# The gate matmuls of h in fp32 from h itself, in four array tiles of 32 columns, instead of fp16 parts

## The chip, the cores and the metric

The kernel runs on one core of one Trainium2 chip. The metric is the device time of the execution in microseconds. TensorE is called PE here (PEld is its weight loads), VectorE DVE, ScalarE ACT, GpSimd POOL and SyncE SP, as in the profile.

## The reference, cut to what matters

x is 32 sequences of 256 tokens with 256 channels, fp32. Two layers stand one behind the other, each added to its input. The first is a conditioned MLP, in which each sequence has its own low-rank (rank 8) adapters; they are made from `cond_1024` and four large weights. The second is a recurrence over the 256 tokens, which starts from `cond_1024` as h:

```python
mid = gelu(x @ base_down + adapter(x))
z   = x + x + mid @ base_up.T + adapter(mid)        # input of the second layer
leak = 1.0 - alpha
def step(h, z_t):
    gate = sigmoid(h @ Wh.T + z_t @ Wz.T + b)
    h_new = tanh(h * leak + gate * z_t)
    return h_new, h_new
out = z + hs                                        # for every token
```

`h @ Wh.T` is 32 x 256 by 256 x 256, in every one of the 256 steps, each of which needs the h of the step before.

## The kernel before, in words

Channels lie on the partitions, in two halves (c for an output or state half, k for the contracted half, m for the half that a matmul writes). The tokens are cut into 16 blocks (n) of TB = 16 steps (s); a block's 16 x 32 tokens are the 512 columns of a PSUM bank. A prologue of some 43 us loads the weights, makes the adapters and prepares blocks 0 and 1. Then all engines run the same double loop over n and s. In each step they do the work of the recurrence and one piece of *side work*: the MLP and the products of z for the next block (called mid in the code) and the block after it (front). The order on each engine is written out by hand.

PE (`@block.tensor`), for each s: `step(n, s)`, then `side_work(s, n)`. The gate's pre-activation of a whole block is gathered in `pre_gate[n % 2][m]`: bias, then the products of z (side work of the block before), and in each step the products of h into the 32 columns of that step. In `step`, `gate_h` (L456 on) issues nine fp16 products and one in fp32: Wh is kept as two fp16 parts (`wh_part[:, 0]` and `[:, 1]`, made in the prologue by three DVE instructions at L901 to L903), and h as `h_hi` and `h_lo`. hi x both parts and lo x the first part stand for the whole product, but for gate 0 and k=1, which is one fp32 product from `h_all`. The order follows the arrival of the parts: `h_hi` of half 0 (4 matmuls), `h_all` of half 1 (fp32, gate 0), `h_lo` of half 0 (closes gate 0, then gate 1), `h_hi` and `h_lo` of half 1 (closes gate 1). An fp32 matmul is two load-matmul pairs in the profile, an fp16 one is a single pair.

Side work of PE in a middle block: s=0 `project_hid` (line L278, array tiles of 32 columns) and a 384-column product, s=6 `project_x` (L278) and another such product, s=3, 5, 10, 13 adapters (L341, four fp32 rows of 256 columns), s=8, 9, 11, 12 one product with the base weight (L303, two fp32 rows of 512 columns), the others products in rounded fp32 parts (L303). `project` writes four tiles at a time: sequence group j goes to partitions 32j to 32j+31 by `tile_position=(0, 32j)`. Where there is no side work left, `keep_busy` issues three 512-column products whose result nobody reads (all of block 15, and s = 8, 9, 11 and 14 of block 14).

ACT (`@block.scalar`), for each s: `gate_tanh` (L634; waits for `gate_ready[c]`, which PE's closing matmul and DVE's leak raise), `early_side_work`, `state_tanh`, which writes h_hi (L642 and L645, fp16) and h_all (L643, fp32) from the same PSUM columns, then `side_work`.

DVE (`@block.vector`), for each s: `scan` (L779, two; each is h x leak + gate x z by one scan over pairs, and waits for ACT's gate), `side_work`, `rest_of_h` (L788, two: h_lo = h_all - h_hi), `leak` (L770, two: h x leak + z into PSUM for the next scan). `mask_piece` (L734) spreads a projection over the adapters' columns; in s=0 and s=1 it takes what `project_hid` of s=0 made.

Of the kernel before, what the change touches and what calls it, by code (L numbers as in the profile page):

```python
# [5 lines left out]
F32 = mybir.dt.float32  # L6
I32 = mybir.dt.int32
BF16 = mybir.dt.bfloat16
F16 = mybir.dt.float16
F32R = mybir.dt.float32r  # L10
ACT = mybir.ActivationFunctionType
ALU = mybir.AluOpType
AX = mybir.AxisListType

P = 128
# [12 lines left out]
def build(nc, x, cond, small, Wt, up, down_in, w1_in, W2, b, out):  # L28
    B, D = cond.shape
    C = D // P  # L30
    R = 8
    TB = 512 // B
# [9 lines left out]
    NQ = BG // QB  # L42
    assert C == 2 and G == 2 and NBLK >= 6

    with ExitStack() as ctx:
        def sb(name, shape, dt=F32):
            return ctx.enter_context(nc.sbuf_tensor(name, shape, dt))
# [4 lines left out]
        def sem(name):  # L52
            return ctx.enter_context(nc.semaphore(name))


        pre_gate = [[bank(f"pre_gate{p}{m}") for m in range(C)] for p in range(2)]
# [7 lines left out]
        ident = sb("ident", [P, P])  # L64
        mask = sb("mask", [P, NQ, QB])
        wT = sb("wT", [P, 2 * C, D])
        wh_rest = sb("wh_rest", [P, C, D])
        wh_part = sb("wh_part", [P, 2, C, D], F16)
        down = sb("down", [P, C, D])
        upT = sb("upT", [P, C, D])  # L70
        up_hi, up_lo = (sb(f"up_{w}", [P, C, D], F32R) for w in ("hi", "lo"))
# [43 lines left out]
        h_all = sb("h_all", [P, 2, C, TB, B])  # L115
        yT = sb("yT", [P, C, TOK])


        h_hi = sb("h_hi", [P, C, B], F16)
        h_lo = sb("h_lo", [P, C, B], F16)  # L120

        s_cond_in, s_small, s_b, s_w, s_up, s_down, s_w1 = (sem(n) for n in (
            "cond_landed", "small_landed", "b_landed", "w_landed", "up_landed", "down_landed", "w1_landed"))
        s_w2 = [[sem(f"w2_landed{i}{k}") for k in range(C)] for i in range(4)]
# [32 lines left out]
        gate_out = sem("gate_out")  # L157
        bias_set = sem("bias_set")
        pre_made = sem("pre_made")
        hi_made, h_made, lo_made = sem("hi_made"), sem("h_made"), sem("lo_made")  # L160

        LAST = NBLK - 1

# [105 lines left out]
        def _(pe):  # L269
# [180 lines left out]
            def step(n, s):  # L450
                t = TB * n + s
                if t == 0:
                    return
                before, last = ((t - 1) // TB) % 2, (t - 1) % TB

                def gate_h(m, weights, h, stop=False):  # L456
                    return pe.matmul(pre_gate[n % 2][m][:, s * B:(s + 1) * B], weights[:, m * P:(m + 1) * P], h,  # L457
                                     start=False, stop=stop, skip_group_check=True)

                pe.wait_ge(hi_made, 2 * (t - 1) + 1)
                for m in range(C):
                    for w in range(2):
                        gate_h(m, wh_part[:, w, 0, :], h_hi[:, 0, :])
                pe.wait_ge(h_made, 2 * t)
                gate_h(0, wT[:, 1, :], h_all[:, before, 1, last, :])
                pe.wait_ge(lo_made, 2 * (t - 1) + 1)
                gate_h(0, wh_part[:, 0, 0, :], h_lo[:, 0, :], stop=True).then_inc(gate_ready[0], 1)
                gate_h(1, wh_part[:, 0, 0, :], h_lo[:, 0, :])  # L470
                pe.wait_ge(hi_made, 2 * t)
                for w in range(2):
                    gate_h(1, wh_part[:, w, 1, :], h_hi[:, 1, :])
                pe.wait_ge(lo_made, 2 * t)
                gate_h(1, wh_part[:, 0, 1, :], h_lo[:, 1, :], stop=True).then_inc(gate_ready[1], 1)

            pe.wait_ge(s_ident, 2)

# [107 lines left out]
                    if k == 0:  # L586
                        mm.then_inc(gate_ready[m], 1)

            pe.wait_ge(s_parts, 3)
            for n in range(NBLK):  # L590
                for s in range(TB):
                    step(n, s)
# [4 lines left out]
        def _(act):  # L597
# [39 lines left out]
            def state_tanh(n, s):  # L637

                for c in range(C):
                    act.wait_ge(pre_made, 2 * (TB * n + s) + c + 1)  # L640
                    if c == 0:
                        act.activation(h_hi[:, c, :], pre[c][:, :, 1], ACT.Tanh, scale=0.5).then_inc(hi_made, 1)  # L642
                    act.activation(h_all[:, n % 2, c, s, :], pre[c][:, :, 1], ACT.Tanh, scale=0.5).then_inc(h_made, 1)  # L643
                    if c == 1:
                        act.activation(h_hi[:, c, :], pre[c][:, :, 1], ACT.Tanh, scale=0.5).then_inc(hi_made, 1)  # L645

            def early_side_work(s, n):
                front, mid = n + 2 < NBLK, n + 1 < NBLK
# [81 lines left out]
        def _(dve):  # L730
            def mask_piece(n, made, masked, dst, bnk, g, c0=0):

                dve.wait_ge(made, n + 1)
                dve.tensor_tensor(dst[:, g, :, :, :],  # L734
                                  bnk[:, c0 + g * TB * QB:c0 + (g + 1) * TB * QB]
                                  .rearrange("p (s o b) -> p s o b", s=TB, o=1).broadcast_to([P, TB, NQ, QB]),
                                  mask[:, :, :].rearrange("p (o j) b -> p o j b", o=1)
                                  .broadcast_to([P, TB, NQ, QB]), ALU.mult).then_inc(masked, 1)
# [29 lines left out]
            def leak_h(c, state, n, s):  # L768

                dve.scalar_tensor_tensor(gl[c][:, :, 1], state, leak_col[:, c:c + 1],  # L770
                                         zp[:, n % 2, c, s, :, 1], ALU.mult, ALU.add).then_inc(gate_ready[c], 1)
# [9 lines left out]
                                           gl[c].rearrange("p b j -> p (b j)"),  # L781
                                           0.0, ALU.mult, ALU.add).then_inc(pre_made, 1)

            def rest_of_h(n, s):
                t = TB * n + s
                for c in range(C):
                    dve.wait_ge(h_made if c == 0 else hi_made, 2 * t + c + 1)
                    dve.tensor_tensor(h_lo[:, c, :], h_all[:, n % 2, c, s, :], h_hi[:, c, :],  # L788
                                      ALU.subtract).then_inc(lo_made, 1)

            def leak(n, s):
                if s == TB - 1:
                    dve.wait_ge(z_made, 4 * (n + 2))
                for c in range(C):
                    leak_h(c, h_all[:, n % 2, c, s, :], *((n, s + 1) if s < TB - 1 else (n + 1, 0)))

            def side_work(s, n):
                front, mid = n + 2 < NBLK, n + 1 < NBLK
                if mid and s in (0, 1):
                    mask_piece(n + 1, v_made, v_masked, v_sb, mlp[0], s)  # L800
                if mid and s in (2, 3) and (n > 0 or (1, s - 2) not in FIRST_LO):
                    hid_lo_piece(n + 1, 1, s - 2)
                if mid and s in (4, 5):
                    z_piece(n + 1, 1, s - 4)
                if mid and s in (6, 7):
                    z_piece(n + 1, 0, s - 6)
                if front and s in (8, 9):
                    mask_piece(n + 2, u_made, u_masked, u_sb, mlp[1], s - 8)
                if mid and s in (10, 11):
                    z_lo_piece(n + 1, 1, s - 10)  # L810
                if mid and s in (12, 13):
                    z_lo_piece(n + 1, 0, s - 12)
                if front and s in (14, 15):
                    hid_lo_piece(n + 2, 0, s - 14)
                if not mid and s in (9, 10):
                    y_piece(s - 9, *TAIL[0])
                if not mid and s in (13, 14):
                    y_piece(s - 13, *TAIL[1])
# [3 lines left out]
            def link(ins):  # L822

                chain[0] += 1
                ins.then_inc(s_dve, 1)
                dve.wait_ge(s_dve, chain[0])
# [32 lines left out]
            def add_bias2(i, bnk):  # L859
                dve.wait_ge(s_wturn, i + 1)  # L860
                for rh in range(2):
                    r0 = 4 * rh
                    dve.tensor_tensor(
                        adapt[:, QS[i], :, :, r0:r0 + 4],
                        bnk[:, :].rearrange("p (r c h b) -> p c h b r", r=4, c=C, h=2)[:, :, rh],
                        biasT[:, QS[i], :, r0:r0 + 4].rearrange("p c (o r) -> p c o r", o=1)
                        .broadcast_to([P, C, B, 4]), ALU.add).then_inc(s_adapt, 1)
# [29 lines left out]
            for g in range(G):  # L897
                mask_piece(1, u_made, u_masked, u_sb, pre_bank[1], g, G * TB * QB)
            add_bias2(2, pre_gate[0][1])
            dve.wait_ge(s_scaled, 2)  # L900
            link(dve.tensor_copy(wh_part[:, 0, :, :], wT[:, 0:C, :]))  # L901
            link(dve.tensor_tensor(wh_rest[:, :, :], wT[:, 0:C, :], wh_part[:, 0, :, :], ALU.subtract))
            dve.tensor_copy(wh_part[:, 1, :, :], wh_rest[:, :, :]).then_inc(s_parts, 1)  # L903
            for g in range(G):
                mask_piece(0, v_made, v_masked, v_sb, pre_bank[1], g)
            add_bias2(3, pre_bank[0])
            for hi, lo, full in ((up_hi, up_lo, upT[:, :, :]), (wz_hi, wz_lo, wT[:, C:2 * C, :])):
                link(dve.tensor_copy(hi[:, :, :], full))
                dve.tensor_tensor(lo[:, :, :], full, hi[:, :, :].bitcast(F32), ALU.subtract).then_inc(s_parts, 1)
# [12 lines left out]
            for n in range(NBLK):  # L922
                for s in range(TB):
                    scan(n, s)
                    side_work(s, n)
                    if n < LAST or s < TB - 1:
                        rest_of_h(n, s)
                        leak(n, s)
            for c in range(C):
                y_piece(c, *TAIL[2])  # L930

# [43 lines left out]
```

## Time and profile before

| | us |
|---|---|
| median of 3 runs (421.45 to 421.73) | 421.49 |
| the profiled execution, its own time | 421.7 |
| its span, first to last instruction | 420.0 |
| PE busy | 410.7 (98%) |
| PE weight loads busy | 301.5 (72%) |
| DVE busy | 365.1 (87%) |
| ACT busy | 289.8 (69%) |
| chain that ended last: PE | 82% |

The span is shorter than the execution's time by what lies around the program. Matmuls are pipelined, so that PE's busy time counts a matmul from its start to its modelled end, and most of these overlap the next one: 98% doesn't say that PE could not do more. The granted TensorE clock is at its full level in all 40 slices of the page.

### The profile page before, as it was taken

The page shows a single profiled execution, that of the slowest core. Times are in us where ns is not written, and L with a number is a line of the kernel's source. Part 1 is how long each engine was busy: PE and PEld are TensorE (multiplying, and loading weights), DVE is VectorE, ACT ScalarE, POOL GpSimd, SP SyncE. Part 2 cuts the span into 40 slices and gives each one's busy share as a digit, 9 for nine tenths or more (in the row PEclk, how much of TensorE's full clock was granted, in tenths as well). Part 3 has the DMA queues.
Part 4 walks back from the last instruction along what each step waited for, and adds up shares of the span by engine and source line. Part 5 has one row for each costly group of instructions (what it writes and reads, how often), then busy time and mean ns, then how long its engine had stood idle before and what let it go on. Part 6 is the DMA issues. An engine that isn't in the chain of part 4 may idle for free.

```text
span 420.0 us, 13718 instructions
## 1 busy us (share of the span) xinstructions
PE 410.7 (98%) x4838; PEld 301.5 (72%) x4838; DVE 365.1 (87%) x1834; ACT 289.8 (69%) x1796; POOL 27.9 (7%) x39
## 2 busy tenths in 40 slices
PE   6989999999999999999999999999999999999997
PEld 3446877777786868777776868687777868686664
DVE  3445889999999999999999999999999999999886
ACT  2123587777777777777777777777777777777554
POOL 2000001010100001010100001010101000010000
PEclk9999999999999999999999999999999999999999
DMA  7980127342443636352423436362424345160301
GB/s 265 423 349 2 52 68 174 99 83 61 106 73 102 102 102 101 103 91 68 103 48 117 88 102 102 101 103 98 75 57 116 64 108 96 52 102 2 48 5 51
DMA packets 11451, 42.67 MB, mean 102 GB/s; under 512 B 1491, under 2 KB 2166, under 8 KB 10358
## 3 DMA queue, kind: packets, MB, share of 16 engines
q0 software_dynamic: 4176, 15.21, 22.6%
q1 hardware_dynamic: 7200, 26.58, 18.2%
q8 instruction: 38, 0.62, 0.6%
q14 instruction: 31, 0.25, 0.2%
q10 hardware_dynamic: 6, 0.00, 0.0%
HBM read 18.19 MB, written 23.59 MB: 99 GB/s over the span
## 4 chain that ended last, share of the span: by engine, by line
PE 82%; DVE 7%; DMA 4%; ACT 3%; SPq 2%; issue 1%; DVEq 0%; ACTq 0%
PE pre_gate L457 26%; PE mlp L303 25%; PE mlp L341 14%; PE pre_gate L303 12%; DMA w<-in_W 4%; PE mlp L278 4%; DVE pre L779 3%; DVE h_lo L788 2%; ACT pre L634 1%; DVE pre L770 1%; SPq L195 1%; ACT h_hi L642 1%; ACT z_hi L613 0%; PE pre_gate L341 0%; ACT h_all L643 0%
## 5 line engine op out<-in xcount | busy, mean ns | idle before, releaser
L779 DVE TENSOR_TENSOR_SCAN pre<-zp,pre 128x64 f32<-128x64 f32 x512 | 121.3, 283 | 25.9 <-ACT pre L634 4.1
L457 PEld LDWEIGHTS pre_gate<-h_hi,wh_part 128*128 128x128 f16 x1530 | 78.5, 96 | 77.3 <-ACT h_hi L642 72.7
L457 PE MATMUL pre_gate<-h_hi,wh_part 128*128 128x32 f16 x1530 | 117.7, 178 | 1.0 <-ACT h_hi L642 1.0
L634 ACT ACTIVATE pre<-pre_gate 128x32 f32<-128x32 f32 x512 | 85.7, 182 | 47.7 <-DVE pre L770 33.4
L770 DVE SCALAR_TENSOR_TENSOR pre<-h_all,leak_col,zp 128x32 f32<-128x32 f32 x510 | 106.1, 253 | 0.0
L457 PE MATMUL pre_gate<-h_all,wT 128*128 128x32 f32 x510 | 102.7, 284 | 0.0
L788 DVE TENSOR_TENSOR h_lo<-h_all,h_hi 128x32 f16<-128x32 f32 x510 | 80.5, 186 | 2.8 <-ACT h_all L643 2.8
L642 ACT ACTIVATE h_hi<-pre 128x32 f16<-128x32 f32 x256 | 50.5, 197 | 46.7 <-DVE pre L779 46.6
L457 PEld LDWEIGHTS pre_gate<-h_all,wT 128*128 128x128 f32 x510 | 75.9, 188 | 0.3
L643 ACT ACTIVATE h_all<-pre 128x32 f32<-128x32 f32 x512 | 72.3, 195 | 0.0
L457 PE MATMUL pre_gate<-h_lo,wh_part 128*128 128x32 f16 x765 | 71.7, 178 | 0.0
L303 PE MATMUL mlp<-xT,down 128*128 128x512 f32 x120 | 68.3, 654 | 2.2 <-DMA xT<-in_x 2.2
L457 PEld LDWEIGHTS pre_gate<-h_lo,wh_part 128*128 128x128 f16 x765 | 63.8, 113 | 0.4
L303 PE MATMUL mlp<-hid_hi,up_hi 128*128 128x512 f32 (+1 forms) x150 | 50.2, 378 | 0.0
L645 ACT ACTIVATE h_hi<-pre 128x32 f16<-128x32 f32 x256 | 49.7, 194 | 0.0
L341 PE MATMUL mlp<-v_sb,a1T 128*128 128x256 f32 x128 | 35.3, 399 | 0.0
L341 PE MATMUL mlp<-u_sb,b2T 128*128 128x256 f32 x120 | 33.1, 399 | 0.0
L257 POOL DMA_DIRECT2D out<-z_lo x14 | 12.0, 856 | 314.3 <-DVE z_lo L764 251.5
L303 PEld LDWEIGHTS mlp<-hid_hi,up_hi 128*128 128x128 f32 x150 | 26.6, 188 | 3.6
L303 PE MATMUL mlp<-hid_hi,up_lo 128*128 128x512 f32 (+1 forms) x75 | 28.2, 376 | 0.0
L613 ACT ACTIVATE z_hi<-zp 128x256 fp32r<-128x256 f32 x60 | 26.1, 435 | 1.8
L742 DVE SCALAR_TENSOR_TENSOR zp<-xT,mlp 128x256 f32<-128x256 f32 x64 | 25.9, 408 | 1.3 <-PE mlp L341 1.3
(125 smaller groups left out, 483.1 us busy)
## 6 DMA issues: line engine op xcount, KB each, us to landing
xT<-in_x SPq DMA_DIRECT2D x16, 512.0 KB, 4.1
w<-in_W SPq DMA_DIRECT2D x8, 1024.0 KB, 15.2
out<-h_all POOLq DMA_DIRECT2D x15, 512.0 KB, 5.5
out<-z_hi SPq DMA_DIRECT2D x14, 512.0 KB, 4.9
out<-z_lo POOLq DMA_DIRECT2D x14, 512.0 KB, 5.3
wT<-in_Wt SPq DMA_DIRECT2D x1, 512.0 KB, 11.0
out<-yT SPq DMA_DIRECT2D x1, 512.0 KB, 2.9
down<-in_down SPq DMA_DIRECT2D x1, 256.0 KB, 2.8
```

The costliest lines, as they stand in the source:

```text
L303: return pe.matmul(out_cols, weights[:, k, m * P:(m + 1) * P], src, start=start, stop=stop, skip_group_check=True)
L341: mm = pe.matmul(by_batch(bank[:, :])[:, :, g * BG:(g + 1) * BG], rows[:, g, m * P:(m + 1) * P], src[:, g, :, :, :].rearrange("p s j b -> ...
L457: return pe.matmul(pre_gate[n % 2][m][:, s * B:(s + 1) * B], weights[:, m * P:(m + 1) * P], h, start=False, stop=stop, skip_group_check=True)
L613: act.activation(z_hi[:, m, half_of(half)], zp[:, n % 2, m, half * SH:(half + 1) * SH, :, 1].rearrange("p s b -> p (s b)"), ACT.Copy).then ...
L634: act.activation(gl[c][:, :, 0], pre_gate[n % 2][c][:, s * B:(s + 1) * B], ACT.Tanh, scale=gate_scale).then_inc(gate_out, 1)
L642: act.activation(h_hi[:, c, :], pre[c][:, :, 1], ACT.Tanh, scale=0.5).then_inc(hi_made, 1)
L643: act.activation(h_all[:, n % 2, c, s, :], pre[c][:, :, 1], ACT.Tanh, scale=0.5).then_inc(h_made, 1)
L645: act.activation(h_hi[:, c, :], pre[c][:, :, 1], ACT.Tanh, scale=0.5).then_inc(hi_made, 1)
L742: dve.scalar_tensor_tensor(zp[:, n % 2, m, half * SH:(half + 1) * SH, :, 1].rearrange("p s b -> p (s b)"), xT[:, n % 2, m, half_of(half)], ...
L770: dve.scalar_tensor_tensor(gl[c][:, :, 1], state, leak_col[:, c:c + 1], zp[:, n % 2, c, s, :, 1], ALU.mult, ALU.add).then_inc(gate_ready[c ...
L779: dve.tensor_tensor_scan(pre[c].rearrange("p b j -> p (b j)"), zp[:, n % 2, c, s, :, :].rearrange("p b j -> p (b j)"), gl[c].rearrange("p ...
L788: dve.tensor_tensor(h_lo[:, c, :], h_all[:, n % 2, c, s, :], h_hi[:, c, :], ALU.subtract).then_inc(lo_made, 1)
```

## The change

All products of h are taken in fp32 from `h_all` and `wT`. Each of the four (gate m, half k) is issued as four matmuls with 32 weight columns and 32 moving columns, on four array tiles side by side, with the result in four groups of 32 partitions. `h_hi`, `h_lo`, `wh_part` and `wh_rest` are gone, with the instructions that made them: two h_hi tanh on ACT and two subtractions on DVE in each step, three DVE instructions in the prologue. PE waits for h_all of half 0, issues both gates of k=0, waits for h_all of half 1, and issues both gates of k=1. DVE's leak waits for h_all half by half. The first mask piece of s=0 moves behind the leak.

```diff
@@ block.tensor, step @@
-                def gate_h(m, weights, h, stop=False):
-                    return pe.matmul(pre_gate[n % 2][m][:, s * B:(s + 1) * B], weights[:, m * P:(m + 1) * P], h,
-                                     start=False, stop=stop, skip_group_check=True)
-                pe.wait_ge(hi_made, 2 * (t - 1) + 1)
-                for m in range(C):
-                    for w in range(2):
-                        gate_h(m, wh_part[:, w, 0, :], h_hi[:, 0, :])
+                def gate_h(m, k, stop=False):
+                    for j in range(NQ):
+                        rows = slice(j * P // NQ, (j + 1) * P // NQ)
+                        mm = pe.matmul(pre_gate[n % 2][m][rows, s * B:(s + 1) * B],
+                                       wT[:, k, m * P + j * P // NQ:m * P + (j + 1) * P // NQ],
+                                       h_all[:, before, k, last, :], start=False, stop=stop, skip_group_check=True,
+                                       tile_position=(0, j * P // NQ))
+                    return mm
+                pe.wait_ge(h_made, 2 * (t - 1) + 1)
+                gate_h(0, 0)
+                gate_h(1, 0)
                 pe.wait_ge(h_made, 2 * t)
-                gate_h(0, wT[:, 1, :], h_all[:, before, 1, last, :])
-                pe.wait_ge(lo_made, 2 * (t - 1) + 1)
-                gate_h(0, wh_part[:, 0, 0, :], h_lo[:, 0, :], stop=True).then_inc(gate_ready[0], 1)
-                gate_h(1, wh_part[:, 0, 0, :], h_lo[:, 0, :])
-                pe.wait_ge(hi_made, 2 * t)
-                for w in range(2):
-                    gate_h(1, wh_part[:, w, 1, :], h_hi[:, 1, :])
-                pe.wait_ge(lo_made, 2 * t)
-                gate_h(1, wh_part[:, 0, 1, :], h_lo[:, 1, :], stop=True).then_inc(gate_ready[1], 1)
+                gate_h(0, 1, stop=True).then_inc(gate_ready[0], 1)
+                gate_h(1, 1, stop=True).then_inc(gate_ready[1], 1)
@@ block.scalar, state_tanh @@
-                    if c == 0:
-                        act.activation(h_hi[:, c, :], pre[c][:, :, 1], ACT.Tanh, scale=0.5).then_inc(hi_made, 1)
                     act.activation(h_all[:, n % 2, c, s, :], pre[c][:, :, 1], ACT.Tanh, scale=0.5).then_inc(h_made, 1)
-                    if c == 1:
-                        act.activation(h_hi[:, c, :], pre[c][:, :, 1], ACT.Tanh, scale=0.5).then_inc(hi_made, 1)
@@ block.vector @@
-            def rest_of_h(n, s):
-                t = TB * n + s
-                for c in range(C):
-                    dve.wait_ge(h_made if c == 0 else hi_made, 2 * t + c + 1)
-                    dve.tensor_tensor(h_lo[:, c, :], h_all[:, n % 2, c, s, :], h_hi[:, c, :],
-                                      ALU.subtract).then_inc(lo_made, 1)
             def leak(n, s):
...
                 for c in range(C):
+                    dve.wait_ge(h_made, 2 * (TB * n + s) + c + 1)
                     leak_h(c, h_all[:, n % 2, c, s, :], *((n, s + 1) if s < TB - 1 else (n + 1, 0)))
...
-                if mid and s in (0, 1):
-                    mask_piece(n + 1, v_made, v_masked, v_sb, mlp[0], s)
+                if mid and s == 1:
+                    mask_piece(n + 1, v_made, v_masked, v_sb, mlp[0], 1)
...
-            dve.wait_ge(s_scaled, 2)
-            link(dve.tensor_copy(wh_part[:, 0, :, :], wT[:, 0:C, :]))
-            link(dve.tensor_tensor(wh_rest[:, :, :], wT[:, 0:C, :], wh_part[:, 0, :, :], ALU.subtract))
-            dve.tensor_copy(wh_part[:, 1, :, :], wh_rest[:, :, :]).then_inc(s_parts, 1)
...
+            dve.wait_ge(s_scaled, 2)
...
                     scan(n, s)
                     side_work(s, n)
                     if n < LAST or s < TB - 1:
-                        rest_of_h(n, s)
                         leak(n, s)
+                    if n < LAST and s == 0:
+                        mask_piece(n + 1, v_made, v_masked, v_sb, mlp[0], 0)
```

## Rows read from the trace of the kernel before

**Rows 1.** The page: busy time by engine, and the chain that ended last by engine.

```profile
PE 410.7 (98%) x4838; PEld 301.5 (72%) x4838; DVE 365.1 (87%) x1834; ACT 289.8 (69%) x1796; POOL 27.9 (7%) x39
...
PE 82%; DVE 7%; DMA 4%; ACT 3%; SPq 2%; issue 1%; DVEq 0%; ACTq 0%
```

**Rows 2.** Timeline, last block: start us, extent us, engine, line, xcount [idle before].

```profile
412.01 0.47 DVE L779 TENSOR_TENSOR_SCAN pre<-zp,pre 128x64 f32<-128x64 f32 x2
...
412.43 0.28 ACT L643 ACTIVATE h_all<-pre 128x32 f32<-128x32 f32 x2
...
412.66 0.37 DVE L788 TENSOR_TENSOR h_lo<-h_all,h_hi 128x32 f16<-128x32 f32 x2 [0.17 <-ACT h_all L643]
...
412.77 0.41 PE L457 MATMUL pre_gate<-h_all,wT 128*128 128x32 f32 x2
...
413.01 0.20 PE L457 MATMUL pre_gate<-h_lo,wh_part 128*128 128x32 f16 x2
...
413.23 0.34 ACT L634 ACTIVATE pre<-pre_gate 128x32 f32<-128x32 f32 x2 [0.43 <-DVE pre L770]
413.45 0.30 DVE L779 TENSOR_TENSOR_SCAN pre<-zp,pre 128x64 f32<-128x64 f32 x1
```

**Rows 3.** Waits, whole span: who waited <- for whom: us in total, times, longest.

```profile
PEld pre_gate L457 <- ACT h_hi L642: 72.7, 210, 0.7
...
ACT pre L634 <- DVE pre L770: 33.4, 101, 3.1
```

**Rows 4.** Timeline of PE, a middle step with a base product.

```profile
201.38 0.59 PE L303 MATMUL mlp<-xT,down 128*128 128x512 f32 x1
201.81 0.26 PE L457 MATMUL pre_gate<-h_hi,wh_part 128*128 128x32 f16 x4
...
202.31 1.10 PE L303 MATMUL mlp<-xT,down 128*128 128x512 f32 x2
203.25 0.20 PE L457 MATMUL pre_gate<-h_hi,wh_part 128*128 128x32 f16 x2
```

**Rows 5.** The chain in order of time, one block: start us, us, engine, tile, line, xcount.

```profile
208.32 0.58 PE mlp L278 x32
...
209.85 1.07 PE mlp L303 x5
...
228.63 1.03 PE pre_gate L303 x4
...
231.60 0.58 PE mlp L278 x32
```

**Rows 6.** The chain in block 14.

```profile
388.29 0.23 DVE h_lo L788 x2
```

**Rows 7.** Groups of instructions: shapes, xcount | busy us, mean ns | idle before.

```profile
L278 PE MATMUL mlp<-hid,adapt 128*32 128x64 f32 x480 | 9.8, 222 | 0.0
```

**Rows 8.** Timeline of PE at a projection: three windows that begin with it.

```profile
208.25 0.26 PE L278 MATMUL mlp<-hid,adapt 128*32 128x64 f32 x4
...
208.25 0.32 PE L278 MATMUL mlp<-hid,adapt 128*32 128x64 f32 x8
...
208.25 0.65 PE L278 MATMUL mlp<-hid,adapt 128*32 128x64 f32 x32
...
208.84 0.45 PE L303 MATMUL mlp<-hid_hi,up_hi 128*128 128x384 f32 x1
```

**Rows 9.** Timeline of PE in the prologue: full-array fp32 matmuls of 32 columns.

```profile
39.15 0.97 PE L578 MATMUL pre_gate<-small_sb,wT 128*128 128x32 f32 x8
```

**Rows 10.** Timeline of PE in the prologue: full array, tiles, full array.

```profile
13.40 1.88 PE L303 MATMUL pre_gate<-xT,down 128*128 128x512 f32 x4
15.21 1.92 PE L503 MATMUL pre_gate<-w,hidT 128*32 128x512 f32 x16
17.07 1.13 PE L303 MATMUL pre_gate<-xT,down 128*128 128x512 f32 x2
```

**Rows 11.** Timeline of DVE in the prologue, behind the casts.

```profile
34.18 0.76 DVE L863 TENSOR_TENSOR adapt<-pre,small_sb 128x256 f32<-128x256 f32 x2 [1.00 <-PE pre L511]
```

More of the change, by code:

```diff
@@ L8 @@
 BF16 = mybir.dt.bfloat16
-F16 = mybir.dt.float16
 F32R = mybir.dt.float32r
@@ L66, in build @@
         wT = sb("wT", [P, 2 * C, D])
-        wh_rest = sb("wh_rest", [P, C, D])
-        wh_part = sb("wh_part", [P, 2, C, D], F16)
         down = sb("down", [P, C, D])
@@ L116, in build @@
         yT = sb("yT", [P, C, TOK])
-        h_hi = sb("h_hi", [P, C, B], F16)
-        h_lo = sb("h_lo", [P, C, B], F16)
         s_cond_in, s_small, s_b, s_w, s_up, s_down, s_w1 = (sem(n) for n in (
@@ L159, in build @@
         pre_made = sem("pre_made")
-        hi_made, h_made, lo_made = sem("hi_made"), sem("h_made"), sem("lo_made")
+        h_made = sem("h_made")
         LAST = NBLK - 1
@@ L587, in _ @@
                         mm.then_inc(gate_ready[m], 1)
-            pe.wait_ge(s_parts, 3)
+            pe.wait_ge(s_parts, 2)
             for n in range(NBLK):
```

## The prediction

> **What bounds the kernel now.** Start with the page: TensorE (PE) is busy 98% of the span, and the chain that ended last is 82% PE [rows 1]. That invites "fewer PE instructions, less time", so look at one step of the recurrence. In the last block, where PE has only filler (`keep_busy`), scan follows scan 1.44 us apart, 412.01 to 413.45 [rows 2]. The loop is: scan of c=0 starts at 412.01, ScalarE has both h_all at 412.71 (412.43 + 0.28), PE starts the fp32 gate matmul of k=1 at 412.77, the closing h_lo matmul of gate 0 at 413.01, ScalarE takes the gate at 413.23, the next scan starts at 413.45. VectorE (DVE) runs a second loop of the same length beside it: h_lo from 412.66, then the leak, then the same gate tanh. The table of waits names both: PE's loads wait on h_hi and the gate tanh on DVE's leak [rows 3]. In a middle block the period is again 1.44 (gate from 201.81, next from 203.25), but there PE is also full: 0.50 us of gate, and then a base product of two 512-column fp32 matmuls for 0.94, up to the next gate [rows 4]. So three limits coincide at 1.44: latency, DVE, PE. A gain needs all three to fall. A block takes 23.29 us (208.32 to 231.60 in the chain) [rows 5].
>
> **What the change does to the two loops.** DVE loses two h_lo subtractions a step. In block 14's chain they take 0.23 of 1.44 us [rows 6], so DVE's loop falls to 1.21. ScalarE no longer makes h_hi; but h_all(1) waits for the scan of c=1, which ends at 412.48, and is not held up by h_hi today, so it is again there at 412.71 and PE starts k=1 at 412.77 [rows 2]. What comes after it shortens: gate 0 is then closed by two groups of four tile matmuls. The last starts g + 0.02 after the first (g, the pace of a group, is worked out below: 0.03), lasts about 0.19 (the 64-column tile matmul lasts 0.222 [rows 7]; 32 columns fewer in two passes take off 0.03, by the pace of 0.056 for 64), and ScalarE starts 0.045 later, as it does today after the f16 matmul of 0.18 that starts at 413.01. That is 412.77 + 0.05 + 0.19 + 0.05 = 413.06 where it is 413.23 now. Latency loop: 1.44 - 0.17 = 1.27 us. The mask piece moved behind the leak at s=0 needs no extra wait: DVE then has leaks to about 0.91 after the scan, adds 0.32, and is free at 1.24, under 1.27. Without that slack it would cost what it overruns, tens of ns in 15 steps.
>
> **What it does to PE.** Removed: nine f16 and two fp32 load-matmul pairs, 0.47 to 0.50 us of gate a step. Added: sixteen tile matmuls, each in two instructions as every fp32 matmul here (480 rows for 15 x 16 tile matmuls [rows 7]), so 32 pairs of 32 columns. No row has this shape. The nearest is `project`: the same 128x32 fp32 weights, 64 moving columns. From 208.25 on a short window shows 4 matmuls, a longer one 8 that end 0.06 later, and all 32 end 0.65 after the start: (0.65 - 0.26)/7 = 0.056 a group of four [rows 8]. So four tiles run at once. The next full-array matmul starts 0.585 after the first tile (208.84 - 208.25): 8 x 0.056 is 0.448, and 0.137 is fixed: about 0.024 for first weights that nothing hides, 0.020 of stagger and 0.093 for leaving tile mode. Gate of the new kernel: 0.137 + 8g.
>
> Bounds of g. Half the columns at the pace of the row gives 0.028; the 128x32x128 fp32 matmuls run at (0.97 - 0.28 - 0.03)/6 = 0.11 for 128 weight columns [rows 9], a quarter of it 0.028, and with a fixed 2 to 5 ns that does not shrink, 0.029 to 0.032. The other end is 0.056: nothing gets faster with fewer columns, because loads or the issue of 8 instructions a group set the pace. I take g = 0.030, nearest to both quotients, because the four-at-a-time bursts of the row show engines waiting for a stream to end and not for instructions. Gate: 0.377 us.
>
> Entering tile mode costs too. Four full 512-column matmuls from 13.40 last 1.88, so with 0.59 for the last [rows 4] they are (1.88 - 0.59)/3 = 0.43 apart, yet the first tile matmul starts at 15.21: 1.81 - 3 x 0.43 = 0.52 after the last, 0.093 more than another full one would [rows 4, 10]. And the first full matmul after tiles holds the next one up 0.54 (1.13 - 0.59) against 0.51 now (1.10 - 0.59): 0.02 more. A side piece therefore costs 0.115 more. Step with a base product: 0.94 + 0.115 + 0.377 = 1.43, against 1.44. The faster gate is nearly eaten by two mode switches in each step.
>
> **The sum.** A middle block has 14 steps whose side work uses the full array. Their pieces in the chain run from 1.07 at 209.85 over eleven of 0.95 to 0.97 to two of 1.03, the first of them at 228.63 [rows 5], 13.66 together; a base piece is 0.95 there and 0.94 by the timeline, so 0.01 comes off each: 13.54. Plus 14 x (0.115 + 0.377) is 20.43. In the two `project` steps (s=0, s=6) tiles follow tiles: 0.137 + 8 x 0.030 + 8 x 0.056 + 0.45 at most, the whole duration of the 384-column piece [rows 8], is 1.27, no more than the latency: 2 x 1.27. Block: 22.97 against 23.29, -0.32; thirteen blocks (1 to 13) -4.2. Block 14: its first half like the others (-0.4), its last eight steps with fillers or two pieces go to 1.27 (-1.4): -1.8. Block 15: 15 steps from 1.44 to 1.27, -2.5; PE with gate, two switches and three fillers is about as long there, a tie, and I let the latency decide. Block 0 carries extra z products on the full array and gains only in its `project` step, and the end loses the h_hi ahead of the last h_all (0.09): -0.3. The three casts of the recurrent weight before the loop bring nothing: soon after them DVE waits 1.00 us for PE's turn of the last adapter anyway, and PE does not wait for DVE there [rows 11]. Sum -8.8 on the profiled execution, whose own time is 421.7 (span 420.0 and 1.7 around it), 0.2 above the median of the runs: 421.5 - 8.8 = 412.7 us.
>
> One ns of g is worth 8 ns a step in 14 steps of 14 blocks, 1.5 us. The change breaks even at g near 0.036.
>
> **Rivals.** (a) Tile weights are not loaded ahead, or pace does not fall with columns: g = 0.056. Gate 0.585, base step 0.94 + 0.115 + 0.585 = 1.64. Block 13.54 + 14 x 0.70 + 2 x 1.41 = 26.2, +2.9; with thirteen of them, +1.2 for block 14's first half and 2 for the rest, +40: 462 us. Against it: at 64 columns load (0.028) and stream (0.056) do overlap, since a group takes 0.056 and not 0.08. For it: only the first group, which ends 0.26 after its start where 0.222 and 0.020 of stagger make 0.24: its own load is in the open [rows 7, 8]. The Trainium skill, "TensorE: Matmul & The Clock Gate", section "The mechanism", has weight loads overlap running matmuls only if the row group differs, and column tiles share theirs; by that rule g would be 0.028 + 0.028, this same rival, and the 64-column row speaks against it.
> (b) The same on a smaller scale: g of 0.036 to 0.045 because 64 instructions a step are more than PE's queue takes in at that pace. The `project` row proves only 0.007 us an instruction; 0.030 a group needs 0.004. At 0.040: 412.7 + 15 = 428 us. For it: never shown for a long run; against it: PE lags behind h by some 0.2 us in the full steps, so instructions can be taken in ahead. It turns slower at 0.036.
> (c) The switches vanish behind the waits for h: then every step is at the latency, 1.27. 255 steps by 0.17 are 43 us: about 378 us. Against it: in the full steps nothing is idle, and both switches stand in rows. Partly true (a switch of 0.07 instead of 0.093), 14 x 14 x 0.045 is 9 us: 404.
> (d) The latencies hold and nothing is gained: a wait I have priced at zero (the first k=0 matmul queued behind side work, with gate tanh, scan and state tanh behind it) restores 1.44: 421 us.
>
> **Chances.** Forecast, g from 0.028 to 0.035: 0.62. Partly or wholly (c): 0.08. (d), within 0.2% of before: 0.05. (b) at or over break-even: 0.17; (a): 0.08. About 0.2% is what a measurement of this kernel can tell from no change. Faster 0.70, same 0.05, slower 0.25. Range 404 (half-hidden switches) to 428 (g of 0.040); the likeliest case alone is 410 to 419.
>
> **What would show it.** Gate matmuls of L457 in bursts of four with burst after burst 0.03 apart (right) or 0.056 (rival a); 0.09 more between the last side matmul and the first tile, and 0.12 from the last tile to the next side matmul; scans 1.27 apart in the last block and 1.43 in middle steps with base products, 1.27 at s=0; no h_lo on DVE, and DVE's gap before the scan grown by about 0.2. The prediction is wrong if the last block's steps stay at 1.44 or the middle steps leave 1.40 to 1.48.

## The result and the profile after

The changed kernel takes 426.39 us (median of 4 runs, 425.29 to 427.35) where the kernel before takes 421.54: ratio 1.0114, 95% interval 1.0087 to 1.0141. It is slower by 4.9 us; I had forecast faster, 412.7. First four lines from the page of the changed kernel: busy times, granted clock in 40 slices, the instruction queue (packets, MB, share of 16 engines) and the chain:

```profile
PE 407.7 (96%) x10192; PEld 261.4 (61%) x10193; DVE 303.4 (71%) x1321; ACT 250.7 (59%) x1284; POOL 28.0 (7%) x39
...
PEclk9999999899999999999999999999999999999999
...
q8 instruction: 80, 1.31, 1.3%
...
PE 89%; DMA 5%; issue 2%; SPq 1%; DVE 1%; ACT 1%; DVEq 0%; ACTq 0%
```

DVE has lost 62 us of work and ACT 39, as the change promises [rows 1]. PE has 10192 matmuls instead of 4838 and is no busier. The line to stop at is the least conspicuous one, the instruction queue q8: 80 packets and 1.31 MB, where the page of before has this:

```profile
q8 instruction: 38, 0.62, 0.6%
```

1.31 MB for PE's 20,500 instructions is 64 bytes each: q8 brings PE its program, 16 KB (256 instructions) at a time. In every trace here the number of its packets is that of PE's instructions divided by 256 and rounded down: 38, 48, 80 or 104. The change doubled that traffic.

Next, step lengths, scan to scan. In blocks 9 to 13, where PE never stands still for long, a block takes 23.09 to 23.10 us against 23.29 before [rows 5], and the last block steps at 1.307 instead of 1.438. But in blocks 1 to 6, 8 and 14 single steps take 1.6 to 3.6 us. The chain of the changed kernel over one of them (start us, us, engine, tile, line, xcount):

```profile
72.44 0.39 PE pre_gate L453 x32
72.83 1.06 PE mlp L334 x4
73.89 0.39 PE pre_gate L453 x32
74.28 1.07 PE mlp L296 x4
75.35 0.30 PE pre_gate L453 x18
75.66 1.89 issue
77.55 0.33 PE pre_gate L453 x11
77.87 1.08 PE mlp L334 x4
```

A regular step is 0.39 of gate and 1.06 of side work. In the third gate shown PE stops after 18 of 32 matmuls and stands 1.89 us on "issue": the profile shows no semaphore, data or engine that it waits for. The timeline of PE at this place (start us, extent us; in brackets the idle time before):

```profile
75.28 0.38 PE L453 MATMUL pre_gate<-h_all,wT 128*32 128x32 f32 x18
77.55 0.33 PE L453 MATMUL pre_gate<-h_all,wT 128*32 128x32 f32 x14 [1.89 <-issue]
```

What the DMA queues of the changed kernel did then is in two windows of the DMA view, 69.5 to 75.1 and 75.1 to 76.5 us (queue, kind: packets, MB, share of 16 engines; in the line of the store: count, KB, us to landing):

```profile
q0 software_dynamic: 257, 0.97, 102.9%
...
out<-h_all POOLq DMA_DIRECT2D x1, 512.0 KB, 10.2
...
q0 software_dynamic: 17, 0.02, 9.1%
q8 instruction: 1, 0.02, 4.1%
```

For 5.6 us GpSimd's accumulating stores (z's low part, then h, one behind the other) hold all 16 engines, and q8 moves nothing. Its next 16 KB start only at 75.3, when the stores are through but for a thin rest (seven packets of 4 KB, one behind the other, from 76.2 to 78.5). PE resumes at 77.55, 1.3 us after that packet has ended. The fetch before had started at 67.7: a distance of 7.6 us where nearly three quarters of them are 3.3 to 5.3 apart. The view of who waited for whom sums it up for the whole run (us in total, times, longest): 6.6 us for matmuls of the gate, 9.1 for their loads, 1.3 for a side product:

```profile
PEld pre_gate L453 <- issue: 9.1, 12, 2.0
...
PE pre_gate L453 <- issue: 6.6, 6, 1.9
...
PE mlp L296 <- issue: 1.3, 1, 1.3
```

The kernel before has no such line for its gate. In the same window, 69.5 to 75.1, it has the same stores and one fetch:

```profile
q0 software_dynamic: 248, 0.88, 83.9%
q8 instruction: 1, 0.02, 1.1%
```

That PE waits there for its program can be read from where it stops. Count PE's instructions in the order of their starts, its sequencer's own among them. Where PE goes on after its six stops of over 0.5 us, 2240, 3264, 4544, 5824, 7104 and 18624 instructions stand before: 192 above a multiple of 256 each time, the same border of a 16 KB packet. Between the prologue and the last matmul the same holds for all 68 stops of over 0.5 us in the traces of the changed kernel and of seven kernels below (192 or, where the trace has one record more, 193), and each ends 1.2 to 1.6 us after a packet of q8 has landed.

The stop has a second cost. First the stretch from 78.8 to 82.2 (us; busy us and instructions of PE, PEld, DVE, ACT and POOL; granted clock, DMA share, GB/s), then two gates of the chain, one in this stretch and one behind it:

```profile
78.80:82.20 3.40, 3.40 (x100) 2.75 (x100) 1.92 (x11) 1.93 (x9) 0.00 (x0) 0.50 0.01 2
```

```profile
81.02 0.59 PE pre_gate L453 x32
...
82.91 0.39 PE pre_gate L453 x32
```

The granted clock is 0.50 there, the lower of its two levels (1.2 GHz), after PE had stood still from 75.66 to 77.55. It is the 8 in the clock line of the page. The three steps that it touches (s=5 to 7 of block 1) take 1.65, 2.06 and 1.74 us, where they take 1.45, 1.38 and 1.38 in the kernel without stops (further down): 1.25 us. The five other stops, of 0.6 to 1.5 us, are followed by no fall of the clock.

### The profile page after: what moved, and what is told of

It is laid out like the page before. It is cut to its first block, busy times and chain, and to the rows that moved or that the text cites. A ratio compares the mean times of both kernels' runs of the same rounds, so it can differ in the third digit from the quotient of the medians.

```text
span 425.1 us, 23417 instructions
## 1 busy us (share of the span) xinstructions
PE 407.7 (96%) x10192; PEld 261.4 (61%) x10193; DVE 303.4 (71%) x1321; ACT 250.7 (59%) x1284; POOL 28.0 (7%) x39
## 3 DMA queue, kind: packets, MB, share of 16 engines
q8 instruction: 80, 1.31, 1.3%
## 4 chain that ended last, share of the span: by engine, by line
PE 89%; DMA 5%; issue 2%; SPq 1%; DVE 1%; ACT 1%; DVEq 0%; ACTq 0%
PE mlp L296 32%; PE pre_gate L453 24%; PE mlp L334 15%; PE pre_gate L296 13%; DMA w<-in_W 5%; PE mlp L271 3%; DVE pre L764 1%; SPq L188 1%; PE pre_gate L334 0%; ACT pre L623 0%; ACT h_all L630 0%; PE pre_gate L492 0%; PE pre L492 0%; SPq L177 0%; PE pre_gate L567 0%
## 5 line engine op out<-in xcount | busy, mean ns | idle before, releaser
L453 PEld LDWEIGHTS pre_gate<-h_all,wT 128*32 128x32 f32 x8160 | 91.9, 112 | 113.3 <-ACT h_all L630 104.2
L630 ACT ACTIVATE h_all<-pre 128x32 f32<-128x32 f32 x512 | 96.2, 198 | 61.3 <-DVE pre L764 61.0
L453 PE MATMUL pre_gate<-h_all,wT 128*32 128x32 f32 x8160 | 121.2, 200 | 7.5 <-issue 6.6
L296 PE MATMUL pre_gate<-z_hi,wz_hi 128*128 128x512 f32 (+2 forms) x75 | 27.3, 430 | 0.2 <-ACT z_hi L602 0.2
L592 ACT ACTIVATE hid<-mlp 128x256 f32<-128x256 f32 x60 | 22.7, 381 | 5.4 <-PE mlp L334 5.4
L743 DVE TENSOR_TENSOR hid_lo<-hid,hid_hi 128x256 fp32r<-128x256 f32 x60 | 24.4, 407 | 1.9 <-ACT hid_hi L595 1.7
L296 PE MATMUL mlp<-hid_lo,up_hi 128*128 128x512 f32 x60 | 25.3, 422 | 0.0
L749 DVE TENSOR_TENSOR z_lo<-zp,z_hi 128x256 fp32r<-128x256 f32 x60 | 24.4, 406 | 0.0
L334 PEld LDWEIGHTS mlp<-v_sb,a1T 128*128 128x128 f32 x128 | 21.8, 189 | 2.9
L616 ACT ACTIVATE pre_gate<-b_col 128x256 f32<-128x256 f32 x60 | 22.9, 381 | 0.0
```

Of the source, the lines that this page charges most:

```text
L296: return pe.matmul(out_cols, weights[:, k, m * P:(m + 1) * P], src, start=start, stop=stop, skip_group_check=True)
L334: mm = pe.matmul(by_batch(bank[:, :])[:, :, g * BG:(g + 1) * BG], rows[:, g, m * P:(m + 1) * P], src[:, g, :, :, :].rearrange("p s j b -> ...
L453: mm = pe.matmul(pre_gate[n % 2][m][rows, s * B:(s + 1) * B], wT[:, k, m * P + j * P // NQ:m * P + (j + 1) * P // NQ], h_all[:, before, k, ...
L616: act.activation(pre_gate[n % 2][m][:, half_of(half)], b_col[:, m:m + 1].broadcast_to([P, HALF]), ACT.Copy).then_inc(bias_set, 1)
L743: dve.tensor_tensor(hid_lo[:, m, half_of(half)], hid[:, m, half_of(half)], hid_hi[:, m, half_of(half)].bitcast(F32), ALU.subtract).then_in ...
L749: dve.tensor_tensor(z_lo[:, m, half_of(half)], zp[:, n % 2, m, half * SH:(half + 1) * SH, :, 1].rearrange("p s b -> p (s b)"), z_hi[:, m, ...
```

## The experiments

All times below are medians; the ratios are to the kernel before, timed beside each on the same chip.

**Is it the stores?** In this kernel GpSimd's loop over the blocks is gone, with the waits for it on ACT, DVE and SyncE; its output lacks h in blocks 0 to 14 and z's low part in blocks 1 to 14:

```diff
-                    pool.dma_start(out[n + 1], z_lo[...], accum_op=ALU.add).then_inc(z_added, 16)
...
-                pool.dma_start(out[n], h_all[...], accum_op=ALU.add).then_inc(h_added[n % 2], 16)
```

> The changed kernel without GpSimd's accumulating stores (z's low part and h are not added to the output; nothing waits for them). Theory A (PE's instruction fetches, 16 KB each and twice as many as before, queue behind the 6 us in which these two stores hold all 16 DMA engines, and PE runs dry in the middle of a gate): the steps of 1.5 to 3.6 us in blocks 1 to 8 and 14 go back to 1.44 and the like, 11 us are gained, about 415 us; longest distance between two fetches under 6 us. Rival B (PE's instructions are fetched too slowly whatever the DMA engines do): the long steps stay, about 426 us.

418.15 us, ratio 0.9912 (0.9888 to 0.9936): 8 us came back. Theory A holds for those; B falls. But two steps of 3.0 and 2.2 us were left in the middle blocks, at s=12 of blocks 5 and 6, which A had not allowed. Chain of this kernel over the first of them, and its DMA view from 173 to 178 us:

```profile
177.76 0.38 PE pre_gate L434 x29
178.13 1.37 issue
179.50 0.25 PE pre_gate L434 x3
```

```profile
q1 hardware_dynamic: 288, 1.05, 72.1%
q8 instruction: 1, 0.02, 1.1%
```

The same stop, behind SyncE's two transfers (x in, z's high part out: 288 packets back to back). So it doesn't take an accumulating store: transfers of another kind and queue bring a stop too.

**Is it the sum of two stores?**

```diff
-                pool.wait_ge(h_made, 2 * TB * (n + 1))
+                pool.wait_ge(h_made, 2 * TB * (n + 1) + 6)
```

> The changed kernel, all work kept; GpSimd only waits for three more steps before it issues the accumulating store of h, so that it no longer follows the one of z's low part directly. Theory A (a fetch is late because the two stores together hold the DMA engines for 6 us): each alone holds them for 3 us, no fetch comes over 5.5 us late, no step over 1.53 us behind block 0, 415 us, faster than the kernel before by 1.5%. Rival B (fetch too slow by itself) and rival C (the time of a store does not matter, each of them alone already delays a fetch too long): 422 to 427 us with long steps left.

432.18 us, ratio 1.0237 (1.0211 to 1.0264): slower than the unmodified change. My theory in its first form fell, rival C held. Two bursts do more harm here than one of twice the length. That they give twice as many occasions to meet a fetch would explain it, but is argued, not shown. Chain of this kernel over one of its eight stops of over 0.5 us:

```profile
96.36 0.20 PE pre_gate L453 x8
96.56 1.36 issue
97.92 0.40 PE pre_gate L453 x24
```

The kernel before with the same later store shows that this store itself is harmless.

> The kernel before the change with the same later store of h. Theory A: it fetches half as many instructions and has no long steps to lose, 421.5 us within 0.2%. If the later store helps by another way than the fetches (less contention for the data DMAs, for instance), this kernel gains too.

421.72 us, ratio 0.9991 (0.9978 to 1.0004): nothing.

**Cut the transfers.** Each 512 KB transfer of the loop becomes four of 32 partitions, one a step, with h's count as the clock; the semaphores that counted 16 a transfer count 64.

```diff
+                for i in range(4):
+                    pool.wait_ge(h_made, 2 * (TB * (n + 1) + 3 + i))
+                    pool.dma_start(out[n][32 * i:32 * i + 32, :], h_all[32 * i:32 * i + 32, n % 2, :, :, :]
+                                   .rearrange("p c s b -> p (c s b)"), accum_op=ALU.add).then_inc(h_added[n % 2], 16)
```

(z's low part likewise at steps 15 to 18, its high part at 8 to 11, x at 11 to 14.)

> The changed kernel with each of a block's four 512 KB transfers (z's high part out, x in, z's low part added, h added) cut into four of 32 partitions, issued one a step over the block's 16 steps. Theory A2 (one undivided burst of 3 to 6 us on the 16 DMA engines is enough to make a 16 KB instruction fetch too late for PE's doubled demand; in this kernel no burst is longer than about 1 us): no step over 1.53 us behind block 0, 23.10 us a block, 415 to 416 us, 1.3% faster than the kernel before. Rival B (fetches are too slow or badly timed by themselves): long steps remain, 420 us or more. Rival D (more and smaller DMAs crowd the fetches more often): as many long steps as before, over 425 us.

416.07 us, ratio 0.9866 (0.9845 to 0.9886), span 414.0. No block from 1 to 13 takes more than 23.11, no step in them more than 1.53. The chain over the same place as in the changed kernel has no stop:

```profile
73.80 0.39 PE pre_gate L470 x32
74.19 1.07 PE mlp L313 x4
75.26 0.39 PE pre_gate L470 x32
75.65 1.06 PE mlp L351 x4
76.71 0.39 PE pre_gate L470 x32
```

The spans differ by 425.1 - 414.0 = 11.1 us, and block by block (the changed kernel against this one) 3.4, 1.4, 1.7, 1.2, 1.6, 0.6, 0.1 and 0.3 us in blocks 1 to 8 and 0.8 in block 14 make up the same 11.1. Of these, 7.9 us are PE's waits on "issue" in the table above and 1.25 the lower clock in block 1; the rest lies around the stops and isn't split further. This version computes everything and beats both kernels.

> The kernel before the change with the same cut transfers. Theory A2: no fetch of it is ever late enough to matter, so 421.5 us within 0.3%. If it gains as much as the changed kernel does, the cut transfers help by something else than the fetches.

421.69 us, ratio 0.9999 (0.9989 to 1.0008). Cutting does nothing for a program that needs 16 KB every 10 us. So the 10 us are the price of doubled instructions together with long transfers, of neither alone.

**Only GpSimd's two cut:**

> The changed kernel with GpSimd's two accumulating stores of a block cut into four parts each, one a step, and SyncE's two transfers (x in, z's high part out) left whole and back to back, a burst of some 4 us over step 7 to 9. By theory A2 this burst alone still makes a fetch late in some blocks, as in the kernel without the accumulating stores (four long steps, 2.9 us): 418 us. If only the slow accumulating transfers hold the fetches up: 416 us, as with all four cut.

418.27 us, ratio 0.9918 (0.9889 to 0.9947), with two steps of 2.8 and 2.0 us at s=12 of blocks 5 and 6, the same places as without the stores at all. A2 held: SyncE's burst costs what it cost there. As this kernel keeps all its work, it also shows that the 8 us of the first experiment came from the transfers and not from the work left out.

**Is it the number of instructions, or something else in the change?** Here the kernel before keeps its parts, its order and its waits, and only issues each product on four tiles:

```diff
-                    return pe.matmul(pre_gate[n % 2][m][:, s * B:(s + 1) * B], weights[:, m * P:(m + 1) * P], h,
-                                     start=False, stop=stop, skip_group_check=True)
+                    for j in range(NQ):
+                        rows = slice(j * P // NQ, (j + 1) * P // NQ)
+                        mm = pe.matmul(pre_gate[n % 2][m][rows, s * B:(s + 1) * B],
+                                       weights[:, m * P + j * P // NQ:m * P + (j + 1) * P // NQ],
+                                       h, start=False, stop=stop, skip_group_check=True,
+                                       tile_position=(0, j * P // NQ))
+                    return mm
```

> The kernel before with its nine fp16 products and one fp32 product of h each issued on four array tiles of 32 columns: fp16 parts, h_hi, h_lo and all waits as before, but 44 load-matmul pairs a step instead of 11. Theory A2 (number of PE instructions times undivided transfers): with 88 gate instructions a step the fetches come every 3.5 us or so and there are as many long steps of 2 us and more as in the changed kernel, or more. Rival E (the long steps come from something else in the change: its order of waits, the fp32 products, fewer waits on DVE): no long steps, all middle steps equal. The regular step should be 1.5 to 1.6 us for the latency of more groups behind h_lo and two mode switches, so 440 to 460 us.

484.14 us, ratio 1.148 (1.134 to 1.163), 43 of 239 steps over 1.8 us. Rival E falls. I had 440 to 460; the regular steps are mostly at 1.44 to 1.55, below what I gave, and it is the stops that were undersized. Part of that is the clock: six stretches of this trace, 20 us together, have a granted clock of 0.50, each close behind a stop of 1.7 to 2.8 us. Its waits:

```profile
PEld pre_gate L459 <- issue: 38.4, 47, 2.9
PE pre_gate L459 <- issue: 28.4, 31, 2.8
```

> The same kernel with fp16 parts on four tiles, and every 512 KB transfer of the loop cut into four, one a step. Theory A2: its long steps go or nearly so, regular steps stay, 10 us or more below the kernel with whole transfers. Rival E: no difference within 1 us.

455.06 us, ratio 1.079 (1.076 to 1.083): 29 us less, as A2 says in direction, but 31 long steps are left where I expected nearly none. Its stops are shorter (1.7 us at most) and no step of it runs at the lower clock, so that the 29 us hold that cost too.

```profile
PEld pre_gate L476 <- issue: 20.0, 40, 1.8
PE pre_gate L476 <- issue: 14.0, 24, 1.7
```

At 104 fetches in 454 us cutting the transfers isn't enough. The shortest distance from one fetch to the next in any trace here is 3.2 us. A middle block of this kernel has 1648 PE instructions; at 1.48 us a step that is an estimated 3.7 us for 256, hardly more than the shortest distance. The changed kernel has 1264, 4.7 us for 256, the kernel before 592 and 10. That fits the stops that are left, but that it alone decides them is not shown.

**The pace of the tiles.** Two tiles of 64 columns instead of four of 32 (`range(2)`, `P // 2`):

> The changed kernel with each product of h in two array tiles of 64 columns instead of four of 32: half as many gate instructions. If the stream of the moving columns sets the pace, a group of two takes 0.03 us as the group of four does, the gate is as long as in the changed kernel, long steps go, and the time is about 415 us. If the weight load sets it (64 columns at half of the 0.112 us of 128), a group takes 0.058, the gate 0.60 and a full middle step 1.66: about 450 us, again without long steps if these come from the number of instructions.

466.28 us, ratio 1.105 (1.103 to 1.107), with 48 fetches, every middle block 26.33 and no long step although the stores are uncut. The gate in the timeline of PE, this kernel and then the changed one, each in short windows from its start and over the whole gate:

```profile
202.83 0.25 PE L453 MATMUL pre_gate<-h_all,wT 128*64 128x32 f32 x2
...
202.83 0.31 PE L453 MATMUL pre_gate<-h_all,wT 128*64 128x32 f32 x4
...
202.83 0.66 PE L453 MATMUL pre_gate<-h_all,wT 128*64 128x32 f32 x16
```

```profile
205.59 0.24 PE L453 MATMUL pre_gate<-h_all,wT 128*32 128x32 f32 x4
...
205.59 0.27 PE L453 MATMUL pre_gate<-h_all,wT 128*32 128x32 f32 x8
...
204.15 0.46 PE L453 MATMUL pre_gate<-h_all,wT 128*32 128x32 f32 x32
204.54 1.12 PE L296 MATMUL mlp<-xT,down 128*128 128x512 f32 x2
205.59 0.35 PE L453 MATMUL pre_gate<-h_all,wT 128*32 128x32 f32 x18
```

Eight groups of two: (0.66 - 0.31)/6 = 0.058 a group. Eight groups of four: (0.46 - 0.24)/7 = 0.031, and 0.032 with fewer roundings, from the eight group starts. Same 32 moving columns, twice the weight columns, 0.026 more: at 64 weight columns the load sets the pace, and the loads of the tiles run beside each other. With 0.11 for 128 weight columns [rows 9] all three paces fit weight columns x 0.83 ns + 5 ns; at 32 weight and 32 moving columns load and stream are of the same size, and no run separates them.

**What bounds the last block.** The kernel with the later h store, with two fillers:

```diff
-                for _ in range(3):
+                for _ in range(2):
```

> As the kernel with the h store apart, with two filler products instead of three in keep_busy (block 15 and four steps of block 14). Steps of block 15 are 1.307 us in the changed kernel, where I forecast 1.27. If the loop of h sets them (scan, state tanh, 8 tile matmuls of k=1, gate tanh): they stay at 1.31 and the time is unchanged within 0.2%. If PE's gate, two mode switches and three fillers set them: they fall towards 1.27 or below, 0.5 us or more are gained. If PE's granted clock falls with fewer fillers, matmuls of that block become longer and the steps too.

The time (433.95, from 430.2 to 437.5, ratio 1.029) says nothing, since the long steps of that kernel scatter more than the question is worth. The last block answers it: 1.306 a step, with three fillers 1.307. Its timeline (start us, extent us; in brackets the idle time before):

```profile
416.94 0.47 DVE L764 TENSOR_TENSOR_SCAN pre<-zp,pre 128x64 f32<-128x64 f32 x2 [0.30 <-ACT pre L623]
417.27 0.38 ACT L630 ACTIVATE h_all<-pre 128x32 f32<-128x32 f32 x2 [0.27 <-DVE pre L764]
...
417.52 0.51 PE L453 MATMUL pre_gate<-h_all,wT 128*32 128x32 f32 x32
...
418.03 0.27 ACT L623 ACTIVATE pre<-pre_gate 128x32 f32<-128x32 f32 x2 [0.39 <-PE pre_gate L453]
418.24 0.47 DVE L764 TENSOR_TENSOR_SCAN pre<-zp,pre 128x64 f32<-128x64 f32 x2 [0.19 <-ACT pre L623]
```

The h loop sets it: scan to both h_all 0.71 (417.65), to the gate tanh 0.38 more, to the next scan 0.21.

**The moved mask piece**, put back ahead of the leak:

> The changed kernel with the mask piece of s=0 ahead of the leak again, as in the kernel before. Step s=0 is 1.307 us in the changed kernel. If the piece is hidden in both places: no change, 426 us as the changed kernel within its spread of 2 us. If its wait for the projection delays leak and gate: s=0 grows by up to 0.2 us in 15 blocks, 3 us; the long steps are as in the changed kernel.

425.84 us, ratio 1.0079 (1.0054 to 1.0105), and step s=0 is 1.305 to 1.309 with the piece in either place. Hidden in both.

## Why the prediction was wrong

The step that failed is the one that prices PE's added instructions only at PE: "32 pairs of 32 columns", 0.377 us a step, and nothing, without a reason, for bringing them. The nearest I came was rival (b), that "64 instructions a step are more than PE's queue takes in at that pace". It looked at the wrong place: the queue takes them at 0.032 a group of four without trouble, in every regular step. What gave out was the supply behind it, and not steadily but where long transfers held a fetch back until PE had run through the instructions it had. That cost 11.1 us of span, the distance between the changed kernel and the one with cut transfers, the lower clock in block 1 included; without it the sign is the forecast one. That 426.4 lies inside my range of 404 to 428 is luck: the upper end stood for a pace of 0.040, which did not occur. The line that should have made me ask stood on the page of before, the instruction queue with its 38 packets: twice the PE instructions are twice the packets.

The rest, against the kernel with cut transfers (416.07, forecast 412.7):

- Pace g: 0.032, forecast 0.030; my bound from the weight loads, with a fixed 5 ns, had it. The reason I gave is not borne out: I had read the bursts of the 64-column row [rows 8] as a stream that ends, and the load with 5 ns fits 128, 64 and 32 weight columns.
- Where the missing time lies: the span fell by 6.0 us (420.0 to 414.0), forecast 8.8. Blocks 1 to 13 gave 2.6 (forecast 4.2), block 14 1.4 (1.8), block 15 2.0 (2.5), the ends 0.1 (0.3). By my 1.5 us per ns the pace alone would miss 3 us, but it isn't there: the fourteen full steps of a block take 20.41 us together, forecast 20.43. The block misses in its two `project` steps, s=0 at 1.305 and s=6 at 1.38 instead of 1.27. These two are also the whole gain: they took 1.546 and 1.437 before, while the fourteen full steps took 20.32 and got 0.1 longer.
- Rival (a), pace 0.056 or loads that don't overlap: does not occur. The rule of the Trainium skill that I weighed there ("TensorE: Matmul & The Clock Gate", section "The mechanism") would have given 0.056 here; the 0.032 of this gate contradicts it.
- Mode switches: held. In the changed kernel the base product's second matmul starts 1.12 - 0.59 = 0.53 after the first (forecast 0.54), the gate 0.52 after that (205.59 - 205.07), and the next full-array matmul 0.39 after the first tile (forecast 0.377 with g = 0.030). Step with a base product 1.44 to 1.45, forecast 1.43.
- Latency loop: 1.307, forecast 1.27. The scan to h_all and the start of k=1 came as forecast. After it I had counted 0.05 + 0.19 + 0.05 to the gate tanh and it takes 0.33: the second group of k=1 starts 0.050 behind the first instead of 0.032, as at the beginning of a gate, and from the end of the closing tile matmul to the tanh it is 0.07, where I had taken 0.045 from the f16 one. The h_lo on DVE and h_hi on ACT went as said, and their time turned into waiting: DVE 92 us for ACT's gate, ACT 64 us for PE.
- Middle block: 23.10, forecast 22.97, before 23.29.
- Mask piece and casts at no cost: the first shown by undoing it, the second only in that the first scan comes at 43.6 and 43.7 us in the two kernels.

So "the faster gate is nearly eaten by two mode switches" held in the full steps, and what the sum counts is worth -1.3% (forecast -2.1%); a resource outside the sum made it +1.1%.

## What to carry to other kernels

When a change multiplies the instructions of an engine, multiply its row in the instruction queue too, and look how long the data transfers beside it keep all DMA engines: here a program of 16 KB every 3 to 5 us did not stand transfers of 512 KB in one piece, one of 16 KB every 10 us did, and one every 4 us stopped even with cut transfers. A stop that the trace puts on "issue" in the middle of a run of matmuls is the sign. Cut transfers to pieces of a microsecond and spread them over the steps before giving up a change with many small instructions; moving an uncut transfer to another place made it worse here.

## What the runs showed of the hardware

- PE's program comes over the same 16 DMA engines as the data, in 16 KB packets, and one of them waited for 5.6 us of stores to end. After a late packet PE resumed 1.2 to 1.6 us behind its end, at an instruction that lies on the border of a packet.
- Which blocks are hit changes with the phase between packets and blocks: a block of the changed kernel has 1264 PE instructions, 16 fewer than the 1280 of five packets, so that the border moves by 16 instructions from block to block. The stops thin out until they vanish after block 8, and return once in block 14. In blocks 9 to 13 fetches are still up to 6.7 us apart, but land 1.4 us or more before PE gets to them.
- The granted clock fell to 0.50, its lower level, behind the longest stop of the changed kernel (1.89 us), and not behind those of 0.6 to 1.5 us. No length of the stop decides it over all traces: it fell behind one of 1.58 us in the kernel with the later store, and not behind one of 1.61 in the kernel with the mask piece back, nor behind two of 2.4 and 2.5 in the one with fp16 parts on four tiles.
- fp32 weight loads on column tiles run beside each other: a group of four with 32 weight columns every 0.032 us, of two with 64 every 0.058, one of 128 every 0.11 [rows 9], all with 32 moving columns.
